# A fused attention, depthwise convolution and group norm: tiles of another shape, the shifted copies at the border of two blocks, and GpSimd's work in longer rows

**Profile.** The page is one execution under the profiler, slowest core; times in us unless marked ns, Lnnn a source line. Parts: engine busy times, 40 slices in busy tenths (PEclk is TensorE's granted clock), DMA queues, the critical chain, the costliest instruction groups (busy, mean ns, idle before and its releaser), DMA issues.

```text
span 1093.2 us, 19338 instructions
## 1 busy us (share of the span) xinstructions
PE 953.1 (87%) x7232; PEld 379.4 (35%) x7232; DVE 909.6 (83%) x1835; ACT 812.6 (74%) x1152; POOL 373.3 (34%) x435
## 2 busy tenths in 40 slices
PE   5789999889898988989898989989898998989880
PEld 5533333333333333323333333333333332333320
DVE  2479888878888897988889898898989888889960
ACT  0148869778786976878697878879788887878890
POOL 3000242514424251442425143332515234151537
PEclk9889999989999998999999999999999999999995
DMA  8561198796979979697997979698897969799538
GB/s 331 215 268 80 44 338 312 254 342 218 345 254 336 328 261 337 218 345 255 328 324 268 348 246 372 235 342 284 308 349 263 326 232 342 261 332 329 234 145 345
DMA packets 57597, 308.65 MB, mean 282 GB/s; under 512 B 6816, under 2 KB 8096, under 8 KB 57248
## 3 DMA queue, kind: packets, MB, share of 16 engines
q1 hardware_dynamic: 57504, 307.42, 78.2%
HBM read 156.40 MB, written 150.99 MB: 281 GB/s over the span
## 4 chain that ended last, share of the span: by engine, by line
DVE 29%; PE 28%; DMA 22%; ACT 12%; issue 4%; POOL 3%; SPq 1%; POOLq 1%; DVEq 0%
DMA out<-ring 14%; PE acc_ps L500 10%; DVE ring L892 9%; PE lg_ps L456 7%; DVE Tlow L870 6%; DMA ring<-in_x 6%; ACT acc_ps L657 5%; DVE T L856 4%; PE tr_ps L477 3%; POOL ring L344 3%; ACT junk L635 3%; PE acc_ps L515 3%; PE acc_ps L508 2%; DVE E L806 2%; ACT L620 2%
## 5 line engine op out<-in xcount | busy, mean ns | idle before, releaser
L500 PE MATMUL acc_ps<-T,Wt 128*128 128x512 f16 (+1 forms) x1728 | 470.9, 403 | 25.1 <-DVE ring L892 24.4
L657 ACT ACTIVATE acc_ps<-acc_ps,gb,gs 128x1024 f32<-128x1024 f32 (+1 forms) x288 | 335.3, 1164 | 179.2 <-PE acc_ps L508 179.1
L344 POOL TENSOR_SCALAR ring<-ring,aff 128x1536 f32<-128x1536 f32 x176 | 283.6, 1622 | 313.4 <-DVE Tlow L870 211.3
L892 DVE SCALAR_TENSOR_TENSOR ring<-acc_ps,ring 128x1024 f32<-128x1024 f32 (+1 forms) x288 | 344.4, 1196 | 14.9 <-PE acc_ps L515 14.1
L635 ACT ACTIVATE junk<-ring 128x1024 bf16<-128x1024 f32 (+1 forms) x288 | 298.4, 1037 | 2.8 <-DVE ring L892 0.9
L500 PEld LDWEIGHTS acc_ps<-T,Wt 128*128 128x128 f16 x1728 | 142.8, 97 | 309.9 <-issue 132.2
L508 PE MATMUL acc_ps<-Tlow,Wt 64*128 64x512 f16 x576 | 189.0, 402 | 16.5 <-DVE Tlow L870 16.5
L870 DVE COPY Tlow<-T 16x1598 f16<-16x1598 f16 (+5 forms) x288 | 192.3, 668 | 4.8
L456 PE MATMUL lg_ps<-ring,A 128*32 128x384 f32 x1536 | 160.8, 540 | 38.2 <-DVE E L806 20.6
L515 PE MATMUL acc_ps<-T,Wt 64*128 64x512 f16 x576 | 181.0, 394 | 4.1 <-ACT acc_ps L657 2.5
L856 DVE COPY T<-tr_ps 128x864 f16<-128x864 f16 (+1 forms) x192 | 108.5, 565 | 40.0 <-PE tr_ps L477 39.8
(11 more groups left out here) (108 smaller groups left out, 575.6 us busy)
## 6 DMA issues: line engine op xcount, KB each, us to landing
ring<-in_x SPq DMA_DIRECT2D x192, 768.0 KB, 7.1
out<-ring SPq DMA_DIRECT2D x176, 768.0 KB, 8.5
out<-staged SPq DMA_DIRECT2D x16, 768.0 KB, 7.4
ring<-in_pos SPq DMA_DIRECT2D x1, 4096.0 KB, 16.0
ring<-in_kwT SPq DMA_DIRECT2D x1, 256.0 KB, 2.9
ring<-in_vwT SPq DMA_DIRECT2D x1, 256.0 KB, 3.1
ring<-in_qw SPq DMA_DIRECT2D x1, 256.0 KB, 3.9
ring<-in_owT SPq DMA_DIRECT2D x1, 256.0 KB, 4.5
```

The source lines that it names most:

```text
L344: nc.gpsimd.tensor_scalar(normalised(j, u), place(j, u), aff[:, 2, h:h + 1], aff[:, 4, h:h + 1], ALU.mult, ALU.add).then_inc(norm_done, 1)
L500: nc.tensor.matmul(acc, Wt[:, h * PASSES + dx, :], T[:, k % 2, 1 + y0:1 + y0 + rows, 1 + x0 + dx:1 + x0 + dx + cols], start=dx == 0 and no ...
L657: return nc.scalar.activation(flat, flat, ACT.Gelu, bias=gb[:, h:h + 1], scale=gs[:, h:h + 1])
L892: nc.vector.scalar_tensor_tensor(out=v, in0=acc.rearrange("p a (y x) -> p (a y) x", x=COLS)[:, 0:TILE_ROWS[k % BLOCKS], :], scalar=1.0, in ...
```

**Timings so far.**

| what | before |
|---|---|
| time, median of 3 runs | 1088.46 us (1084.56 to 1090.32) |
| profiled execution: time / span | 1094.94 / 1093.2 us |
| busy: TensorE / VectorE / ScalarE / GpSimd | 87% / 83% / 74% / 34% of the span |
| DMA | 308.65 MB, 282 GB/s on the mean |
| GpSimd's units (L344, into `ring`) | 176 x 1622 ns |
| `add_x` (L892) | 288 x 1196 ns |
| shifted copies (L870), 16 x 1598 elements | 128 x 568 ns |
| shifted copies (L870), 32 x 1598 elements | 64 x 1021 ns, 65.3 us in all |
| shifted copies (L870), 32 x 1698 elements | 16 x 583 ns |
| squares (L635) with their read of the sum (ScalarE) | 298.4 + 54.6 us |
| VectorE idle until logits are there (L795 <- L456) | 44.0 us, 48 times |
| TensorE idle until shifted copies are there (L508 <- L870) | 16.5 us, 15 times |
| chain that ended last, by engine | VectorE 29%, TensorE 28%, DMA 22%, ScalarE 12% |

**Reference program.**

```python
xp = x + resize(pos_embed, (1, c, h, w), 'bilinear')
q = einsum('bchw,dc->bhwd', xp, q_w) + q_b             # per pixel
k = prototypes[0] @ k_w.T + k_b
v = prototypes[0] @ v_w.T + v_b
attn = softmax(einsum('bnc,pc->bnp', q, k) * c ** -0.5)  # 16 weights per pixel
out = einsum('bnp,pc->bnc', attn, v)
out = einsum('bchw,dc->bdhw', out, out_w) + out_b
dw = depthwise_conv3x3(out, dw_w)                      # SAME padding
out = out + gelu(batch_norm(dw))                       # exact gelu
y = out + x
return group_norm(y, groups=8) * gn_g + gn_b           # mean, var over (32, h, w)
```

**Change tried.** The three strips of a half of the channels become three tiles of other shapes: rows 0 to 15 x columns 0 to 63, rows 16 to 31 x columns 0 to 63, and 32 rows x columns 64 to 95. The numbers of pixels stay (the block at the top has 31 rows). The first tile needs only the first half of the rows of `T` and `Tlow`, and its waits ask for no more. The first part of the shifted copies for block t + 1 is made at the end of block t, and the second part in block t + 1 itself, behind its first `add_x`; before, both were made in the last third of block t. GpSimd's units 0, 2, 1, 3, 4 run in one row after the probabilities of one block, 5 to 9 after those of the next, 10 and 11 after those of the one after it; before, their starts were also tied to the ends of shifted copies.

```diff
--- before.py
+++ after.py
@@ -21,15 +21,16 @@
 GROUP = C // 8
 EPS = 1e-5
 ROWS = 32
-COLS = 32
 BLOCKS = H // ROWS
-STRIPS = W // COLS
+WIDE, NARROW = 64, 32
+STRIPS = 3
 TILES = HALVES * STRIPS
 PIX = ROWS * W
 RING = 2 * BLOCKS
 PAIRS = B // 2
 LAST = B * BLOCKS
 HROWS = ROWS // 2
+SIZE = ROWS * NARROW
 
 SPANS = [(y, HROWS, h) for y in range(0, H, HROWS) for h in range(HALVES)]
 UNITS = len(SPANS)
@@ -43,7 +44,7 @@
 FIRST_ROW = (0, ROWS - 1, 2 * ROWS - 1)
 TILE_ROWS = (ROWS - 1, ROWS, ROWS)
 WINDOWS = (ROWS, ROWS + 1, ROWS + 2)
-GROUPS = ((8, 8, 8, 8), (9, 8, 8, 8), (9, 9, 8, 8))
+GROUPS = ((9, 8, 8, 7), (9, 8, 8, 8), (9, 9, 8, 8))
 T2G = 4
 EDGE = 3
 COUNT = (TILES, TILES, TILES + 1)
@@ -88,7 +89,7 @@
         L0 = sb("L0", [P, BLOCKS, JROWS * W])
         Ls = sb("Ls", [P, JROWS // 2 * W])
         E = sb("E", [W, ROWS, NP])
-        junk = sb("junk", [P, 2, ROWS * COLS], BF16)
+        junk = sb("junk", [P, 2, SIZE], BF16)
         Wt = sb("Wt", [P, HALVES * PASSES, P], F16)
         A32 = sb("A32", [P, HALVES, 32])
         idf = sb("idf", [P, P])
@@ -201,11 +202,25 @@
                 return lg_ps[:, 0:2 * W].rearrange("p (h x) -> p h x", h=HALVES)
             return acc_ps[:, buffer(k, n), :, :]
 
+        def area(k, n):
+
+            strip = tile_of(k, n)[1]
+            if strip == 0:
+                return 0, HROWS, 0, WIDE
+            if strip == 1:
+                return HROWS, TILE_ROWS[k % BLOCKS], 0, WIDE
+            return 0, TILE_ROWS[k % BLOCKS], WIDE, W
+
+        def size(k, n):
+
+            y0, y1, x0, x1 = area(k, n)
+            return (y1 - y0) * (x1 - x0)
+
         def pixels(k, n):
 
-            h, strip = tile_of(k, n)
-            y0 = FIRST_ROW[k % BLOCKS]
-            return image(k // BLOCKS)[:, h, y0:y0 + TILE_ROWS[k % BLOCKS], strip * COLS:(strip + 1) * COLS]
+            y0, y1, x0, x1 = area(k, n)
+            top = FIRST_ROW[k % BLOCKS]
+            return image(k // BLOCKS)[:, tile_of(k, n)[0], top + y0:top + y1, x0:x1]
 
         def edge(k, h):
 
@@ -352,17 +367,16 @@
                 normalise(b, 2)
                 statistics(b, 1)
                 normalise(b, 1)
-                pool.wait_ge(low_ready, 2 * t + 1)
                 normalise(b, 3)
                 normalise(b, 4)
-                pool.wait_ge(low_ready, 2 * t + 2)
+                pool.wait_ge(probs_ready, t + 2)
                 normalise(b, 5)
                 normalise(b, 6)
-                pool.wait_ge(probs_ready, t + 2)
                 normalise(b, 7)
                 normalise(b, 8)
-                pool.wait_ge(low_ready, 2 * t + 4)
                 normalise(b, 9)
+                if t + 2 < LAST:
+                    pool.wait_ge(probs_ready, t + 3)
                 normalise(b, 10)
                 normalise(b, 11)
             statistics(B - 1, 0)
@@ -488,9 +502,10 @@
                 acc = accumulator(k, n)[:, part]
                 if tile_of(k, n) is None:
                     return part, ROWS, 1, 0, W, acc
-                h, strip = tile_of(k, n)
-                rows = TILE_ROWS[k % BLOCKS] - HROWS if part else HROWS
-                return h, part * HROWS, rows, strip * COLS, COLS, acc[:, 0:rows * COLS]
+                y0, y1, x0, x1 = area(k, n)
+                middle = y0 + 512 // (x1 - x0)
+                first, end = (middle, y1) if part else (y0, middle)
+                return tile_of(k, n)[0], first, end - first, x0, x1 - x0, acc[:, 0:(end - first) * (x1 - x0)]
 
             def taps(k, n, part):
 
@@ -520,8 +535,8 @@
 
                 before = not (isinstance(at, int) and at == 0)
                 k1, n1 = (k, n - 1) if n else ((k - 1) % RING, COUNT[(k - 1) % BLOCKS] - 1)
-                if n == 0:
-                    until(pe, low_ready, 2 * (RING * i + k + 1))
+                if n < 2:
+                    until(pe, low_ready, 2 * (RING * i + k) + n + 1)
                 low_taps(k, n, 0)
                 if before:
                     until(pe, gelu_done, at)
@@ -559,8 +574,8 @@
 
                     for n in range(COUNT[kb]):
                         at = PASS * i + BEFORE[k] + n
-                        if n == 0:
-                            until(pe, t2_copied, T2G * (t + 1))
+                        if n < 2:
+                            until(pe, t2_copied, T2G * t + T2G // 2 * (n + 1))
                         if tile_of(k, n) is None:
                             until(pe, sub_done, 2 * m + 1 if fronted(m) else 2 * LAST)
                         else:
@@ -631,8 +646,8 @@
                                          accum_out=total[:, 1, BLOCKS * STRIPS:]).then_inc(sq_done, 1)
                     return
                 c = column(k, n)
-                size = TILE_ROWS[k % BLOCKS] * COLS
-                nc.scalar.activation(out[:, 0:size].rearrange("p (y x) -> p y x", x=COLS), pixels(k, n), ACT.Square,
+                y0, y1, x0, x1 = area(k, n)
+                nc.scalar.activation(out[:, 0:size(k, n)].rearrange("p (y x) -> p y x", x=x1 - x0), pixels(k, n), ACT.Square,
                                      accum_out=total[:, tile_of(k, n)[0], c:c + 1]).then_inc(sq_done, 1)
 
             SQUARES = [((-2, -1), (), (0,), (1,), (2,), ()),
@@ -653,7 +668,7 @@
                     nc.scalar.activation(acc[:, 0], acc[:, 0], ACT.Gelu, bias=gb[:, 0:1], scale=gs[:, 0:1])
                     return nc.scalar.activation(acc[:, 1], acc[:, 1], ACT.Gelu, bias=gb[:, 1:2], scale=gs[:, 1:2])
                 h = tile_of(k, n)[0]
-                flat = acc.rearrange("p a b -> p (a b)")[:, 0:TILE_ROWS[k % BLOCKS] * COLS]
+                flat = acc.rearrange("p a b -> p (a b)")[:, 0:size(k, n)]
                 return nc.scalar.activation(flat, flat, ACT.Gelu, bias=gb[:, h:h + 1], scale=gs[:, h:h + 1])
 
             exponent(0)
@@ -889,7 +904,8 @@
                     last.then_inc(y_done, 1)
                     return
                 v, c = pixels(k, n), column(k, n)
-                nc.vector.scalar_tensor_tensor(out=v, in0=acc.rearrange("p a (y x) -> p (a y) x", x=COLS)[:, 0:TILE_ROWS[k % BLOCKS], :],
+                y0, y1, x0, x1 = area(k, n)
+                nc.vector.scalar_tensor_tensor(out=v, in0=acc.rearrange("p a (y x) -> p (a y) x", x=x1 - x0)[:, 0:y1 - y0, :],
                                                scalar=1.0, in1=v, op0=ALU.mult, op1=ALU.add,
                                                accum_out=total[:, tile_of(k, n)[0], c:c + 1]).then_inc(y_done, 1)
 
@@ -965,6 +981,8 @@
                             add_x(k1, n if n >= 0 else COUNT[k1 % BLOCKS] + n, PASS * i + BEFORE[k] + n)
 
                     finish_tile(-2)
+                    if begun:
+                        shift_probs(t, k, 1)
                     if kb != 1:
                         front(add_l0, m, mb, 0)
                     ahead(sum_exp, t + 1)
@@ -992,16 +1010,15 @@
                     if kb == 2:
                         finish_tile(3)
                     copy_ahead(2)
-                    shift_ahead(0)
                     front(add_l0, m, mb, 1)
                     copy_ahead(3)
                     finish_tile(3 + (kb == 2))
                     if kb == 2:
                         sum_half(b + 1, 0)
-                    shift_ahead(1)
                     front(subtract_max, m, 1)
                     if kb == 2:
                         take_means(b + 1, 0)
+                    shift_ahead(0)
 
             passes(dve, body)
             for n in (-2, -1):
```

**Outcome.** Change in run time: +3.2%.

The kernel became slower: 1126.73 us (median of 4 runs, 1125.84 to 1133.53) against 1089.39 us (4 runs of the kernel before beside it), a ratio of 1.0317 with a 95% interval of 1.0275 to 1.0359. The profiled execution spans 1124.3 us, before 1093.2. TensorE's clock is not the reason: its mean granted value is 0.965 in the changed kernel's profile and 0.958 in the profile before.

The account below looks back on a forecast made before the run. Two engines set the pace in turns, VectorE around the shifted copies, beside a DMA chain of stores and loads. A gain of 7 us (0.5 us per image over 15) and 1 us for tile shapes gave 1080 us, range 1063 to 1098 us.

Parts of the forecast that it names:

- the second part of the copies fills time in which VectorE waits for logits: Shifted copies on VectorE: their second part was said to run inside VectorE's waits for logits, 44 us.
- 2.2 us of VectorE's time saved per image: VectorE before the probabilities: some 2.2 us ahead per image, most becoming a longer wait for the load, 0.5 us getting through.
- the collisions: Both copy parts in one block per image: 2.83 us beside a GpSimd unit, 1.74 us alone; 29 us in all.
- Little of it reached the end: Stretch beside the DMA chain: of the saving only 0.5 us per image over 15 images, 7 us, gets through.
- TensorE's waits for the copies: TensorE's 16.5 us of waits for the shifted copies were to go too.
- The chain of unit, store, load and logits: DMA chain beside the copies: unit 5's store starts 0.8 us later, the load lands within about 1 us of before.
- the strongest to a slower kernel: VectorE gains nothing, unit 5 is 3 us late, about 1 us per image reaches logits: 14 us, 1102 us; slower overall 0.22.
- The shape of the tiles: Longer tile rows change squares and add_x by tens of ns each at most: 1 us, an estimate.

**Why the prediction was wrong.**

The forecast was a small gain, 1080 us with a range to 1098 us; measured were 1126.73 us.

**The main cause of the loss** is that both parts of the shifted copies were put between the last subtraction of the maxima in a block and the sum of the exponentials, where the order of VectorE's instructions is the chain. With the first part alone back in the middle of the block, the kernel took 1092.17 us (0.9991 of the kernel before, 0.9947 to 1.0034), against 1126.73 us (1.0317, 1.0275 to 1.0359) with both at the border of two blocks. Between the subtraction and the sum, ScalarE finishes a gelu, loads a table (1.28 us) and makes the exponential (0.63 us). In the stretch from the last block of an image to the first of the next this leaves VectorE 2.88 us. One `add_x` (1.21 us) and one part of the copies (1.67 us) fit exactly, the other part (1.74 us) comes on top. In that stretch the sum started 0.4 us behind the end of the exponential with one part there and 2.2 us with two, and the block grew by 1.79 us, the length of one part. It is the number of parts and no single place: with one part there ahead of the `add_x` the kernel took 1093.06 us (ratio 1.0022), with both behind it 1131.81 us (1.0383).

**What the copies left behind.** In the middle of the block they had stood in waits for TensorE's logits. These waits are now empty: 74.9 us where there were 44.0, and 37.6 us where there were 5.9. So VectorE was less busy (889.4 against 909.6 us) in a longer kernel.

**The step that failed** is the sum's missing term. The prediction said that the second part of the copies fills time in which VectorE waits for logits, and took the first part's move as free; it never asked what stands behind the first part at the end of the block. It counted 2.2 us of VectorE's time saved per image and nothing against them. The measured term is 1.7 us, the length of one part, for a stretch that ends in no other wait, 2.0 us with the two images in which TensorE's clock fell to 0.93. An image has three stretches, one per block. The one with the collisions (20.45 us before, 20.43 after) spent its whole saving on the term; this is argued from the two sums, and no run shows it alone. The one in which TensorE waits for the input load (22.37, then 22.31) hid it. The third, from the last block of an image to the first of the next, had neither: 20.48 us became 22.46 us. Over 15 images that is some 30 of the 31 us that the span grew.

**A second step failed** and did little harm. In the changed order the next probabilities release GpSimd's unit 5. VectorE was to reach them 2.2 us earlier, since the collisions lay before them. It reached them 0.02 us earlier on the mean (20.43 against 20.45 us behind the probabilities before them).

**What was right.** GpSimd's units and the shifted copies do slow each other by what was read, and this cost left: the copies went from 192.3 to 164.4 us, 28 of the 29 us foretold. Little of it reached the end, as foretold, but the reason given (the chain of stores and loads hides it) holds for one of the three stretches only. The claim that the second part at the border costs nothing was right: with it there and the first part back, the time was that of the kernel before. TensorE's waits for the copies, which were to go, fell only from 16.5 to 10.5 us.

**The chain of unit, store, load and logits** came out as foretold at its end, and partly by luck. Unit 5 of GpSimd's twelve per image did become the unit that the load waits for. Its store was to start 0.8 us later than the old one at that point. In the image looked at it started 22.40 us behind the probabilities that start the image's units, against 19.75 us, 2.65 us later, since VectorE had gained nothing. The emptier queue made up for almost all of it (6.15 us for the store instead of 8.60, where "slightly" emptier was foretold), and the logits came 36.2 us behind those probabilities instead of 35.7: half a microsecond later. This is the way that the prediction named as the strongest to a slower kernel: VectorE gains nothing, unit 5 is 3 us late, and 14 us are lost. Its first two steps happened, but the stretch with this wait did not grow. With GpSimd's rows kept and both parts of the copies back, the kernel took 1095.15 us, so the rows did not cause the loss. With GpSimd's old waits put back alone it took 1216.97 us, since the units then ran over VectorE's work on the probabilities.

**The shape of the tiles** was foretold at 1 us, and alone gave 1088.99 us, 0.998 of the kernel before (0.9936 to 1.0023): no difference. With both parts of the copies back and GpSimd's long rows kept (1095.15 us, ratio 1.0012), the rows are harmless, although they run over the copies (209.7 us in all).

**Why the second part may leave the middle of the block at no loss** is read from the traces, in the stretch from the last block of an image to the first of the next, and no run tests it. With the second part gone from ahead of them, the maxima came 12.18 us behind the last probabilities, 13.37 us before; but the exponential started at 15.30 us, 15.46 before. ScalarE's gelu, and not the maxima, now sets its start: the gelu ended 0.9 us behind the last subtraction, and the table load followed it within 0.02 us. So the time saved ahead of the maxima became time behind them (8.26 us from the maxima to the probabilities instead of 7.12), and that is where the second part now stands. The first part was passed on too, but this room was full, and its old place gave nothing back, since the addition behind it waits for TensorE in any case (2.26 us without the part, 0.61 us with it).

**What to carry to other kernels.**

An operation in an in-order stream costs by what stands behind it, not by its length: 1.74 us were free where the next operation waited for another engine, and cost 1.79 us per block where it was the chain. Before moving filler work, look for the wait that it stands in (the idle time of the operation behind it, which will grow) and for the latency that it is to be hidden in (the time from the last input of another engine's step to its output, with what that engine still finishes first), and count how many pieces fit: here 2.88 us held one `add_x` and one part. A saving of busy time (28 us here) says nothing until it is known for each stretch of the period what ends it. Starts that are tied to another engine's progress, as GpSimd's here, must be chosen anew when that engine's order changes: left as they were, they cost 8% more.

**What the runs showed of the hardware that was not expected.**

TensorE can be slow after a wait. In the kernel with the moved copies and GpSimd's old waits, it stood nearly idle for 4 us (0.87 us busy) until the probabilities came, and then worked for 6 us at a granted clock of 0.50, the level of 1.2 GHz, before it was back near 2.4 GHz (0.92 in the next 2 us). How much time this cost the kernel was not measured. The kernel before has such falls too, though not in the image looked at (1.00 in each of three stretches of 21 us from 577 to 640 us): in 11 of the 14 stretches from block 0 to 1 of its images the mean granted clock is 0.92 or 0.93. In one of them TensorE was busy for 1.65 us of the 4 us up to 210.7 us, and then had 0.50 for 2 us and more. These stretches are no longer for it (20.4 us, and 20.4 to 20.7 us in the three at 1.00). In the changed kernel 13 of the 14 stay at 1.00.

VectorE and GpSimd block each other for nearly whole instructions, and in both directions. With GpSimd's row of units over the first part of the copies, three copies that take 1.74 us alone took 4.32 us, and the units 1723 ns on the mean instead of 1622 in the kernel before. Timeline of the kernel with the first part back (start us, duration us):

```profile
577.89 4.32 DVE L885 COPY Tlow<-T 32x1598 f16<-32x1598 f16 x3
579.26 4.28 POOL L359 TENSOR_SCALAR ring<-ring,aff 128x1536 f32<-128x1536 f32 x2
```

With the unit that starts at 577.66 us ahead of them, three units and three copies, which take 3 x 1.62 + 1.74 = 6.60 us when each is alone, filled the 5.88 us up to 583.54 us: little of it overlapped. The Trainium skill (SBUF — State Buffer, "Who interferes with whom") says the same of VectorE's instructions in the modes that use both of its ports: the pair of ports that it shares with GpSimd is an exclusive lock, and the loser "**fully blocks** (not throttle)". The traces here agree. It also says there that a VectorE instruction with two inputs in SBUF contends with a GpSimd instruction that reads SBUF, and one with a single such input, outside those modes, does not. The traces agree here too. In the kernel with the moved copies and GpSimd's old waits the scaling of `E` (inputs `E` and `rs`) took 1556 ns on the mean in the 29 cases that met a unit of GpSimd, and 744 ns in the other 19. `add_x`, with one input in PSUM and one in SBUF, did not grow (1211 ns on 1024 elements there, 1208 ns before).

Small operations suffer too. GpSimd's first operation of the statistics (128 x 1 elements) took 193 ns on the mean before. In the changed kernel it took 447 ns in the 15 cases that fell beside a copy at the border and 193 ns in the other 17.
